# Two reordered chains and six dummy products ahead of the loop of the first attention

## The diff under test

TensorE's steps ahead of the loop are put into another order: both `gates_of_keys(6)` and `(7)` and `turn(4)` come ahead of `sum_forget(0)`, `turn(5)` behind it. Three pairs of f32 products of the identity with 512 columns of the context (`stay_warm`) are put in: ahead of `sum_forget(0)`, ahead of `turn_max(0)` and ahead of `turn(6)`. They write into banks whose contents are not read any more, and nothing reads their results. On VectorE, `norm(4)` and `norm(5)` come earlier, the quantization of the first feed-forward weights (five parts) moves behind the last gate strip, its other three parts from tiles 11, 14 and 19 of the loop to tiles 7 and 8, and `value_mean(2)` and `(3)` into tiles 2 and 4. The split of the second running maximum moves from VectorE to GpSimd. For the first quarter the normalizers, head squares and head roots come one tile later. ScalarE copies `turn(5)`'s rows earlier and makes the masks of `q` later.

```diff
--- before.py
+++ after.py
@@ -301,6 +301,13 @@
             split_g(1)
+            late_max, late_rest = m.gmax_parts[:, 1], m.g_t[:, 1, :]
+            pool.wait_ge(sm.gmax, 2)
+            rows_step.link(pool.tensor_copy(late_max[:, 0], m.gmax_t[:, 1, :]))
+            rows_step.link(pool.tensor_tensor(late_rest, m.gmax_t[:, 1, :], late_max[:, 0], ALU.subtract))
+            rows_step.link(pool.tensor_copy(late_max[:, 1], late_rest))
+            rows_step.link(pool.tensor_tensor(late_max[:, 2], late_rest, late_max[:, 1], ALU.subtract))
+            pool.sem_inc(sm.gmax_split, 1)
             pool.wait_ge(sm.out_scale, 1)
...
@@ -455,22 +462,18 @@
             statistics(3)
-            for part in range(3):
-                quantize_weights(part)
+            root(2)
             gates_out(0)
-            root(2)
+            norm(4)
             log_forget(0)
-            norm(4)
+            norm(5)
             log_gates(0)
...
             split_max(0)
-            norm(5)
             norm(6)
...
             row_max(0)
-            for part in (3, 4):
-                quantize_weights(part)
             dve.wait_ge(m.tanh_ready, 1)
...
@@ -479,7 +482,8 @@
             dve.tensor_scalar(m.gate_strips[:, 1, :], strip_banks[1], m.gate_bias[:, 0:1], None, ALU.add).then_inc(sm.strips_out[1], 1)
-            value_mean(2)
+            for part in range(5):
+                quantize_weights(part)
...
@@ -549,25 +553,26 @@
                     log_forget(1)
-                if n == 2:
-                    value_mean(3)
+                if n in (2, 4):
+                    value_mean(2 + (n == 4))
                 if n == 3:
...
                     running_max(1)
-                if n == 6:
-                    split_max(1)
                 if n == 7:
                     row_max(1)
-                if n in (11, 14, 19):
-                    quantize_weights(5 + (11, 14, 19).index(n))
+                    quantize_weights(5)
+                if n == 8:
+                    quantize_weights(6)
+                    quantize_weights(7)
...
                         next_statistics(k - 2, range(4, QT))
-                    if at == 1:
+                    late = k == 1
+                    if at == 1 + late:
                         normalizers(k - 1)
-                    if at == 2:
+                    if at == 2 + late:
                         head_squares(k - 1)
...
@@ -635,6 +640,10 @@
+            def stay_warm(count, bank):
+                for _ in range(count):
+                    pe.matmul(bank, m.ident[:, :], context[:, 0:512], start=True, stop=True)
+
             def sum_forget(a):
...
@@ -672,20 +681,23 @@
             turn_gates(0)
+            gates_of_keys(6)
+            gates_of_keys(7)
+            turn(4)
+            stay_warm(2, banks[2])
             sum_forget(0)
-            turn(4)
+            turn(5)
             turn_order(0)
...
             gates_of_rows(4)
+            stay_warm(2, banks[2])
             turn_max(0)
-            turn(5)
             gates_of_rows(5)
+            stay_warm(2, banks[5])
             turn(6)
-            for g in (6, 7):
-                gates_of_keys(g)
-                if g == 6:
-                    turn(7)
-                gates_of_rows(g)
+            turn(7)
+            gates_of_rows(6)
+            gates_of_rows(7)
             turn_gates(1)
...
@@ -823,21 +835,21 @@
             soft_plus(0)
-            masks_of(range(1, 3))
+            mask(1)
             rows_out_turned(4)
+            rows_out_turned(5)
             act.wait_ge(sm.g_turned, 1)
...
             cast_right(3)
-            masks_of(range(3, 5))
-            rows_out_turned(5)
-            masks_of(range(5, 7))
+            mask(2)
             rows_out_turned(6)
-            mask(7)
+            mask(3)
             rows_out_turned(7)
+            masks_of(range(4, 6))
             exp_max(0)
-            masks_of(range(8, 12))
+            masks_of(range(6, 12))
...
@@ -879,7 +891,7 @@
                     row_root(QUARTERS + k - 2, quarter(k - 2))
-                if k > 0 and at == 2:
+                if k > 0 and at == 2 + (k == 1):
                     head_root(k - 1)
...
                     rows_out(k - 2, range(2 * (at - 3), 2 * (at - 2)))
```

## The computation

```python
def xattn(q, k, v, igate_w, igate_b, fgate_w, fgate_b, out_w):   # q: normalized x, k = v: context
    gi = concatenate([q, k, v], axis=-1)                          # 64 x 64 rows, 3 x 128 features
    ig = (gi @ igate_w.T + igate_b).transpose(0, 2, 1)            # 8 heads
    fg = (gi @ fgate_w.T + fgate_b).transpose(0, 2, 1)
    cs = cumsum(log_sigmoid(fg), axis=-1)
    log_D = where(causal, cs[..., :, None] - cs[..., None, :], -inf) + ig[..., None, :]
    max_log_D = max(log_D, axis=-1, keepdims=True)
    C = einsum('bhsd,bhtd->bhst', qh, kh) / sqrt(dh) * exp(log_D - max_log_D)
    normalizer = maximum(abs(C.sum(-1, keepdims=True)), exp(-max_log_D))
    h = einsum('bhst,bhtd->bhsd', C / (normalizer + 1e-6), vh)
    return normalized_by_head(h) * out_w
x = x + tanh(g_xattn[0]) * xattn(layernorm(x), ctx, ctx, ...)

def weight_fake_quant(w):
    scale = max(abs(w), axis=1, keepdims=True) / 127
    return clip(round(w / scale), -128, 127) * scale
```

## Baseline

| what | value |
| --- | --- |
| time, median of three | 300.17 us (299.69 to 300.9) |
| profiled execution | 300.82 us |
| its span on the slowest core (core 1) | 299.1 us |
| spans of the eight cores | 293.4 to 299.1 us |
| TensorE busy | 219.5 us, 73% of the span |
| VectorE busy | 217.6 us, 73% |
| ScalarE busy | 177.6 us, 59% |
| GpSimd busy | 104.6 us, 35% |
| granted TensorE clock, mean of core 1 | 0.857 |

### Its profile

How to read it: one execution, slowest core, us unless ns; L and a number is a source line. 1 busy time by engine, 2 the same in 40 slices (tenths; PEclk the granted TensorE clock), 3 DMA queues, 4 the chain that set the end, 5 groups by cost and what they waited for, 6 DMA issues and landing times. The chain is left out here.

```text
span 299.1 us, 5694 instructions; the slowest of 8 cores (293.4 to 299.1 us)
## 1 busy us (share of the span) xinstructions
PE 219.5 (73%) x2020; PEld 139.8 (47%) x2020; DVE 217.6 (73%) x529; ACT 177.6 (59%) x353; POOL 104.6 (35%) x154
## 2 busy tenths in 40 slices
PE   0048468999989998001866428989999669999996
PEld 0012313555545555001322015368798447888875
DVE  5379996768999698984599977762662755886782
ACT  1536475578879968362897539446261128857640
POOL 7710027214437863625765300096800000013111
PEclk9998677999999999755697955885999577999999
DMA  4979120002000000002389525100000000700001
GB/s 120 268 202 313 24 54 5 2 2 56 0 2 2 3 1 2 0 0 70 24 263 302 43 56 79 22 2 0 2 2 4 0 1 4 282 0 1 2 0 35
DMA packets 28184, 16.85 MB, mean 56 GB/s; under 512 B 16572, under 2 KB 24612, under 8 KB 27876
## 3 DMA queue, kind: packets, MB, share of 16 engines
q1 hardware_dynamic: 26828, 15.97, 21.0%
q10 hardware_dynamic: 1328, 0.53, 0.7%
HBM read 15.62 MB, written 0.87 MB: 55 GB/s over the span
## 5 line engine op out<-in xcount | busy, mean ns | idle before, releaser
L699 PE MATMUL banks<-q_masked,context 64*64 64x256 f32 x256 | 34.4, 388 | 0.0
L1702 POOL TENSOR_TENSOR KT<-KT,stage_xt 128x512 f32<-128x512 f32 x6 | 7.8, 1293 | 70.1 <-DVE stage_xt L1731 70.1
L1780 ACT ACTIVATE W_raw<-banks,b_cols 128x512 f32<-128x512 f32 x32 | 21.1, 684 | 10.4 <-PE banks L1802 9.5
L845 ACT ACTIVATE decay<-banks 128x512 f32<-128x512 f32 x32 | 19.0, 596 | 11.1 <-PE banks L707 10.6
L489 DVE TENSOR_TENSOR c_t<-banks,decay 128x512 f32<-128x512 f32 x32 | 21.8, 686 | 4.0 <-ACT decay L845 2.3
L717 PE MATMUL banks<-values,c_t 128*64 128x34 f32 x512 | 21.1, 227 | 2.7 <-DVE c_t L489 2.6
L781 ACT ACTIVATE q_masked<-q_masked,q_mask 128x512 f32<-128x512 f32 x32 | 22.6, 726 | 0.0
L84 DVE BATCH_NORM_STATS2 row_stats<-X 128x6 f32<-128x128 f32 x72 | 15.4, 279 | 9.7 <-DMA X<-in_x_dram 5.7
L717 PEld LDWEIGHTS banks<-values,c_t 128*64 128x64 f32 x512 | 17.5, 137 | 9.9 <-DVE c_t L489 5.3
L1722 DVE TENSOR_TENSOR h_l<-W_raw,h_h 128x512 fp32r<-128x512 f32 x32 | 20.5, 682 | 0.0
L1127 ACT ACTIVATE silu<-banks,gu_scale 128x512 f32<-128x512 f32 (+1 forms) x24 | 15.9, 690 | 5.9 <-PE banks L1171 5.5
(11 more groups left out here) (346 smaller groups left out, 605.1 us busy)
## 6 DMA issues: line engine op xcount, KB each, us to landing
context<-in_ctx_t_dram SPq DMA_DIRECT2D x4, 512.0 KB, 13.2
C<-in_ctx_v_dram SPq DMA_DIRECT2D x4, 512.0 KB, 7.6
W_raw<-in_W_dram SPq DMA_DIRECT2D x1, 2048.0 KB, 12.3
C<-weight_dram SPq DMA_DIRECT2D x2, 1024.0 KB, 7.1
X<-in_x_dram SPq DMA_DIRECT2D x3, 512.0 KB, 11.1
pos_right<-pos_dram SPq DMA_DIRECT2D x12, 64.0 KB
X<-in_x_dram ACTq DMA_DIRECT2D x1, 512.0 KB, 16.2
CT<-in_ctx_t_dram SPq DMA_DIRECT2D x1, 256.0 KB, 3.9
```

The source lines that it names most:

```text
L699: ins = pe.matmul(out[half, :, c, :], context[half, tokens], m.q_masked[half, :, tokens], start=True, stop=True)
L845: act.activation(m.decay[n % len(m.decay)][:, :], banks[4 + n % 2], ACT.Exp).then_inc(sm.exped, 1)
L1780: act.activation(m.h[c][:, :], m.ps[UP[c]], ACT.Gelu, bias=m.b1_cols[:, 4 * e + c:4 * e + c + 1]).then_inc(sm.gelu, 1)
```

## Forecast, written ahead of the run

TensorE was taken to bound the stretch ahead of the loop: last gate turn 2.7 us earlier, some 0.6 us eaten before the loop, about 0.5 us gained later; -2.6 us, rounded to -2.4 us, gives 297.8 us, range 295.2 to 300.8 us.

## Measured

Run time went up by 5.4%.

The changed kernel took 316.47 us (315.69 to 318.35), the kernel before beside it on the same chip 300.53 us: a ratio of 1.0545, 95% interval 1.0472 to 1.0619. It is slower by 15.9 us where 2.4 us less had been forecast. The profiled execution took 315.94 us; its cores span 306.6 to 314.2 us, and core 1 is the slowest again, as before (299.1 us).

What follows compares the result with a forecast made beforehand.

Steps and rivals of the forecast that it cites:

- priced at 0.6 us: Right before the loop: six masks on ScalarE and five quantization parts on VectorE (about 4 us) eat some 0.6 us.
- TensorE sets the time ahead of the loop: Ahead of the loop: TensorE is the limit, slowed by its own gaps of 4.04 and 2.10 us and a 0.50 clock.
- the last gate turn was to come 2.7 us earlier: End of the stretch ahead of the loop: filled gaps and the held clock, less the dummies' cost, gain 2.7 us.
- The dummies hold the clock: Ahead of the loop: if the clock stays at 1.00, one gate product and two turns lose 1.9 us more.
- 3.1 us for the dummies: Ahead of the loop: the third pair adds 2.1 us; the first two start the stretch about 1 us later.
- 1.9 us for the clock they hold: Ahead of the loop: excess that one gate product and two turns lose at clock 1.00, 1.9 us.
- In the loop the gain lasts: In the loop: TensorE is mostly full, so the gain made ahead of it lasts to the loop's end.
- VectorE's full stretch: Where VectorE is busy 5.93 of 6 us and TensorE 4.98 us: losing quantization gives about 0.5 us.
- The strongest way to the other side: Ahead of the loop: clock falls anyway, each dummy costs 1.92 us, the running maximum's chain waits; 303.5 us; slower 0.14.

## Review

### Why the prediction was wrong

The change was forecast to gain 2.4 us and cost 15.9 us. **The main cause is one move that the forecast priced at 0.6 us: VectorE's quantization of the feed-forward weights now stands ahead of the products of scores and decay that TensorE waits for, beside GpSimd's work, and TensorE's clock falls to half in or right behind the gaps that this opens.** With the quantization spread over eight tiles of the loop and everything else of the change kept, the kernel took 298.98 us instead of 316.47 us.

1. *TensorE sets the time ahead of the loop; filling its gaps and keeping the clock makes that stretch shorter.* Right, and more than forecast: the last gate turn was to come 2.7 us earlier, and counted from the first gate turn it came 4.7 us earlier on core 1 (21.9 us before, 17.2 us after) and 3.5 us on the mean of the eight cores. The two products of the keys, moved into the former gap, ran side by side at full clock (1.05 us for both, against 1.92 us for one at the low clock before), and the granted clock at 44 us was 1.00 instead of 0.50.

2. *The dummies hold the clock.* They do: with the quantization spread over the loop, six cores stay at 1.00 from 28 us to the loop and two are at 0.50 for 3.4 us, where without the dummies all eight are, for 3.4 to 10.2 us. But they are not what shortens the stretch. Without the six of them, all else as changed, it took 18.5 to 20.6 us on the eight cores, against 20.1 to 22.6 us with them and 23.2 to 26.0 us before. The reordering, not the dummies, gives the gain. The forecast's own terms say as much: 3.1 us for the dummies against 1.9 us for the clock they hold is a loss of 1.2 us, and on the mean of the cores the stretch is 1.1 us longer with them (20.8 against 19.7 us). In the kernel with the quantization spread they make no difference (299.15 us without, 298.98 us with).

3. *Five parts of quantization on VectorE, about 4 us, and six masks on ScalarE right before the loop eat 0.6 us.* This is the step that failed: a price for which the forecast gave no working, and with no wait of TensorE in it. The masks did no harm: ScalarE waited 0.29 us for the first decay product. The five parts took 7.6 us, from 44.89 to 52.5 us on core 1, since two of them ran beside GpSimd's subtraction of the value means and took 2.54 and 2.17 us instead of 0.96 and 0.56 us. The durations that make 4 us came from a place where GpSimd was idle; in its loop the kernel before had one part of 352 columns at 2.18 us beside GpSimd and 0.35 us without. TensorE then idled 3.39 us for the first product of scores and decay. With GpSimd's subtraction for the first three quarters left out, and the quantization in the same place, the parts were short again, the first gap was gone, and the kernel took 296.26 us. For the mechanism, "SBUF — State Buffer" of the Trainium skill, in the section "SBUF: two separate sides", says that VectorE and GpSimd share one pair of ports, which one of them holds for a whole instruction while the other is blocked, where VectorE works in a two-port mode, or reads two inputs from SBUF beside a GpSimd operation that reads it too. The trace agrees as far as durations can show it: three small operations of VectorE, each under 0.4 us by themselves, took 2.21, 1.97 and 1.85 us beside GpSimd's of about 2 us.

4. *In the loop the gain lasts, and VectorE's full stretch, once it is rid of some quantization, gives 0.5 us.* Wrong in sign. The parts moved from three tiles into two neighbouring ones met GpSimd's scaling of the first quarter and its next subtraction, took 6.0 us for three small operations, and opened a second gap on TensorE, 4.41 us, on six of the eight cores. On the other two GpSimd's operations began after these three, which took 0.28 to 0.35 us each, and there was no second gap; TensorE was slower there, too, as its clock had not yet come back from the first fall. With the three moved parts alone put back to tiles 11, 14 and 19, the second gap and the second fall of the clock were gone on all cores, and the kernel took 310.83 us.

5. *The clock was looked at only ahead of the loop.* The forecast had seen that a gap of 4.04 us brings the clock to 0.50 and keeps it there though TensorE works; it did not ask where the change makes new gaps. The two new ones stand in front of a part of the loop where TensorE has no idle time, and where a tile takes 3.45 us at 0.50 and 1.92 us at 1.00. With seven further dummies in the two gaps, and VectorE's work unchanged, the clock stayed at 1.00 on all cores, the loop took 70.2 us instead of up to 84.8 us, and the kernel 305.04 us. So of the 21.2 us by which the slowest core's loop grew, about 6.6 us are waits and 14.6 us clock. "TensorE: Matmul & The Clock Gate" of the Trainium skill, in the section "HAM oscillation — how this bites in real kernels", describes a kernel whose TensorE falls back to the low clock in each wait for a DMA. The two falls here agree with it; their waits were for VectorE, and the low clock lasted 17.1 and 20.5 us on core 1.

6. *The strongest way to the other side: the clock falls in spite of the dummies, and each of them costs 1.92 us, 303.5 us.* It did not come about: a pair took 1.88 to 1.98 us, 0.94 to 0.99 us each. (Its terms, 11.5 us of dummies against some 7 us of gaps, would make 304.7 us; the forecast does not say how it comes to 303.5 us.) That the kernel became slower is no support for it: the loss came by a way that the forecast did not name.

The account for core 1: 4.7 us gained ahead of the loop, 21.2 us lost in it, +16.5 us, with +15.1 us in the span. What stays open is why the half clock lasts 3.4 us on one core and 27.3 or 30.7 us on another after the same gap of 3.4 us; no run varied that. Nor was there a kernel with the second gap alone, so its share of the loss is not shown by itself.

### What to carry to other kernels

When work is moved on an engine that is off the critical path, look at who waits for the next instruction behind it, and take its duration from a row where its neighbours are as busy as in the new place; f32 operations of VectorE that take 0.3 to 0.6 us alone took up to 2.4 us beside long ones of GpSimd. Gaps of 3.4 and 4.4 us on TensorE ahead of dense work cost more than twice their own length here, through the clock, so first remove the wait; dummies in the gaps recovered 11.4 of 15.9 us, moving the cause all of it. And a dummy is worth its time only where the clock it holds is spent on more work than it takes: ahead of this loop it was not.

### What the runs showed of the hardware

- After a gap of 3.4 us TensorE stayed at a granted clock of 0.50 while it was busy, for 3.4 us on two cores and 27.3 us on two others, in one execution of the kernel with the last three parts put back to tiles 11, 14 and 19. In the loop of the changed kernel the sums at 0.50 were 13.7 to 37.5 us by core. Reckoning with one core's figure in place of the slowest one's is why 304 us was expected and 310.83 us measured for the kernel with one gap left.
- Gaps of 1.3 to 1.8 us at the head of the loop, on four cores of the kernel without dummies, brought no fall of the clock. Ahead of the loop of the same kernel, gaps of 1.96 and 1.44 us on core 1 each came with 3.4 us at 0.50, at the end of the first and 1.2 us after the second. So the length of one gap alone does not tell whether the clock falls.
- VectorE's operation on 352 columns took 0.34 us alone and 2.21 us when it began 0.3 us behind one of GpSimd's of 2.29 us. It ended 0.2 us after GpSimd's did, as it would if it had waited for the whole of it and not shared with it.
